# Embedding a vision tower's patches: the loads split four chunks and two, the identity in the second one's rows, the bias rows as a small transfer of their own

### What does this kernel compute?

```python
def _L0_tok_ref(x, W, b):
    patches = extract_patches(x, 16)                     # (32, 16, 768)
    return jnp.einsum('bnd,ed->bne', patches, W) + b     # (32, 16, 192)

h = _L0_tok_ref(x, L0_tok_W, L0_tok_b)
h = jnp.concatenate([jnp.broadcast_to(cls_tok, (h.shape[0], 1, h.shape[2])), h], axis=1)
h = h + _L0_attn_ref(_layernorm(h, axis=-1), ...)
h = h + _L0_ffn_ref(_layernorm(h, axis=-1), ...)
...
```

### What was edited?

- A new tile `first` holds the six chunks and, in the last 128 columns of each row, the identity. The old place of the chunks, `shared`, keeps only its later use.
- The first transfer brings chunks 0 to 3 and the last one chunks 4 and 5 together with the identity, in the same rows.
- Between them the pack `p_first` is issued. It has only the two rows with values, 2x260 floats in place of 128x388.
- The product of the bias rows stands behind chunk 3 and contracts over 2 rows in place of 128; the last chunk's product closes the sum. The gate's bias product in the mixtures uses the same two indicator rows.

```diff
+IN_CH_FIRST = 4
...
-    "p_tok": [("ind", 128, T), ("tokb", 128, D), ("ident", 128, 128)],
+    "p_first": [("ind", 2, T), ("tokb", 2, D)],
...
-        shared = sb("shared", [128, max(IN_CH * (D + T), CH * TAPS * KC)])
-        patches = shared[:, 0:IN_CH * (D + T)].rearrange("p (c w) -> p c w", c=IN_CH)
+        first = sb("first", [128, IN_CH * (D + T) + 128])
+        patches = first[:, 0:IN_CH * (D + T)].rearrange("p (c w) -> p c w", c=IN_CH)
+        ident = first[:, IN_CH * (D + T):]
+        shared = sb("shared", [128, CH * TAPS * KC])
...
-            half = IN_CH // 2
-            for f in range(2):
-                sp.dma_start(patches[:, f * half:(f + 1) * half, :],
-                             A["patches"][:, f * half:(f + 1) * half, :]).then_inc(patches_in[f], 16)
-            sp.dma_start(packs["p_tok"][:, :], A["p_tok"][:, :]).then_inc(packed["p_tok"], 16)
+            cut = IN_CH_FIRST * (D + T)
+            sp.dma_start(first[:, 0:cut], A["patches"][:, 0:cut]).then_inc(patches_in[0], 16)
+            sp.dma_start(packs["p_first"][0:2, :], A["p_first"][0:2, :]).then_inc(packed["p_first"], 16)
+            sp.dma_start(first[:, cut:], A["patches"][:, cut:]).then_inc(patches_in[1], 16)
...
                 for c in range(IN_CH):
-                    if c % (IN_CH // 2) == 0:
-                        pe.wait_ge(patches_in[c // (IN_CH // 2)], 16)
-                    pe.matmul(o, patches[:, c, D:D + T], patches[:, c, 0:D], start=(c == 0), stop=False)
-                pe.wait_ge(packed["p_tok"], 16)
-
-                pe.matmul(o, V["ind"], V["tokb"], start=False, stop=True).then_inc(tok_psum, 1)
+                    if c in (0, IN_CH_FIRST):
+                        pe.wait_ge(patches_in[c // IN_CH_FIRST], 16)
+                    last = pe.matmul(o, patches[:, c, D:D + T], patches[:, c, 0:D], start=(c == 0), stop=(c == IN_CH - 1))
+                    if c == IN_CH_FIRST - 1:
+                        pe.wait_ge(packed["p_first"], 16)
+
+                        pe.matmul(o, V["ind"][0:2, :], V["tokb"][0:2, :], start=False, stop=False)
+                last.then_inc(tok_psum, 1)
...
-                        pe.matmul(ps[0:T, G_BANK, 0:E], V["ind"], V[f"gwb{L}"], start=True, stop=False)
+                        pe.matmul(ps[0:T, G_BANK, 0:E], V["ind"][0:2, :], V[f"gwb{L}"][0:2, :], start=True, stop=False)
```

More of the change, by code:

```diff
@@ L281, in build_tower @@
         stored = sem("stored")
-        ident = V["ident"]
         def weights_of(U):
@@ L1297, in layout @@
     w = I["L0_tok_W"].reshape(D, 16, 16, 3).transpose(3, 1, 2, 0).reshape(IN_CH, 128, D)
-    patches = [np.ascontiguousarray(np.concatenate([w, pt[c].reshape(IN_CH, 128, T)], 2).transpose(1, 0, 2))
-               for c in range(CORES)]
-    ind = np.zeros((128, IMAGES, SEQ), f)
+    patches = [np.concatenate([np.concatenate([w, pt[c].reshape(IN_CH, 128, T)], 2).transpose(1, 0, 2).reshape(128, -1),
+                               np.eye(128, dtype=f)], 1) for c in range(CORES)]
+    ind = np.zeros((2, IMAGES, SEQ), f)
     ind[0, :, 1:] = 1
     ind[1, :, 0] = 1
-    S["ind"] = ind.reshape(128, T)
-    S["tokb"] = np.zeros((128, D), f)
+    S["ind"] = ind.reshape(2, T)
+    S["tokb"] = np.zeros((2, D), f)
     S["tokb"][0] = I["L0_tok_b"]
     S["tokb"][1] = I["cls_tok"].reshape(D)
-    S["ident"] = np.eye(128, dtype=f)
     S["wqkv0"] = chunks(np.concatenate([I["L0_attn_wq"].T, I["L0_attn_wk"].T, I["L0_attn_wv"].T], 1),
```

### What does the profiler show before the change?

How to read it: one execution, slowest core, us unless ns; L and a number is a source line. 1 busy time by engine, 2 the same in 40 slices (tenths; PEclk the granted TensorE clock), 3 DMA queues, 4 the chain that set the end, 5 groups by cost and what they waited for, 6 DMA issues and landing times.

```text
span 178.6 us, 3723 instructions; the slowest of 8 cores (177.9 to 178.6 us)
## 1 busy us (share of the span) xinstructions
PE 171.5 (96%) x1386; PEld 152.0 (85%) x1386; DVE 92.7 (52%) x357; ACT 67.4 (38%) x275; POOL 2.7 (2%) x11
## 2 busy tenths in 40 slices
PE   7999999999999999999999999999899999999993
PEld 4678899897679789889999999999688799899982
DVE  2067747569467866767546464655777620111011
ACT  3024128451221023128454647687212224434330
POOL 4000001000000000000000000000000000000000
DMA  5999999999999999500299997999700000000000
GB/s 143 236 317 325 324 333 320 338 342 316 336 346 333 336 332 355 191 0 0 51 299 285 320 324 272 322 304 285 282 0 6 0 0 4 0 0 0 6 0 12
DMA packets 6138, 35.69 MB, mean 200 GB/s; under 512 B 676, under 2 KB 1128, under 8 KB 5096
## 3 DMA queue, kind: packets, MB, share of 16 engines
q1 hardware_dynamic: 6120, 35.45, 60.9%
HBM read 35.39 MB, written 0.05 MB: 199 GB/s over the span
## 4 chain that ended last, share of the span: by engine, by line
PE 88%; DVE 5%; DMA 2%; issue 1%; ACT 1%; DVEq 0%
PE ps L633 23%; PE ps L600 21%; PE ps L636 13%; PE ps L369 10%; PE ps L364 3%; DMA shared<-patches_dram 2%; PE ps L378 2%; PE ps L560 2%; PE ps L432 2%; PE ps L455 2%; PE ps L476 2%; PE ps L407 1%; DVE st L898 1%; PE ps L526 1%; PE ps L492 1%
## 5 line engine op out<-in xcount | busy, mean ns | idle before, releaser
L600 PE MATMUL ps<-ring,actT 128*68 128x192 f32 x244 | 52.9, 327 | 1.1 <-DVE actT L1166 0.6
L633 PEld LDWEIGHTS ps<-xm,ring 128*128 128x128 f32 x392 | 50.9, 191 | 1.7 <-issue 0.6
L633 PE MATMUL ps<-xm,ring 128*128 128x68 f32 x392 | 50.9, 268 | 0.0
L369 PE MATMUL ps<-filler 128*128 128x256 bf16 x237 | 31.8, 281 | 1.7 <-POOL filler L852 1.1
L600 PEld LDWEIGHTS ps<-ring,actT 128*68 128x68 f32 x244 | 29.3, 141 | 4.8 <-DVE actT L1166 1.2
L636 PE MATMUL ps<-xlow,ring 128*128 128x136 f32 x196 | 29.8, 284 | 0.0
L369 PEld LDWEIGHTS ps<-filler 128*128 128x128 bf16 x237 | 23.2, 102 | 6.8 <-DVE mv L899 2.1
L636 PEld LDWEIGHTS ps<-xlow,ring 128*128 128x128 f32 x196 | 26.6, 190 | 0.5
L787 ACT ACTIVATE gate<-ps,bias_of 128x68 f32<-128x68 f32 x65 | 16.0, 317 | 21.1 <-PE ps L636 21.0
L1190 DVE SCALAR_TENSOR_TENSOR h<-ps,cw,h 68x192 f32<-68x192 f32 x22 | 9.0, 409 | 25.8 <-PE ps L600 25.8
L787 ACT ACTIVATE lin<-ps,bias_of 128x68 f32<-128x68 f32 x65 | 16.2, 336 | 0.0
(11 more groups left out here) (196 smaller groups left out, 161.3 us busy)
## 6 DMA issues: line engine op xcount, KB each, us to landing
ring<-W_dram SPq DMA_DIRECT2D x24, 864.0 KB, 24.8
ring<-W_dram SPq DMA_DIRECT2D x8, 1152.0 KB, 9.1
p_l<-p_l_dram SPq DMA_DIRECT2D x1, 955.0 KB, 10.1
p_l<-p_l_dram SPq DMA_DIRECT2D x1, 905.0 KB, 28.2
shared<-patches_dram SPq DMA_DIRECT2D x2, 390.0 KB, 4.7
p_l<-p_l_dram SPq DMA_DIRECT2D x1, 595.0 KB, 7.7
ring<-W_dram SPq DMA_DIRECT2D x1, 576.0 KB, 20.1
p_m<-p_m_dram SPq DMA_DIRECT2D x1, 368.0 KB, 8.8
```

Source lines behind the costliest of these rows:

```text
L369: pe.matmul(ps[:, bank, 0:256], filler[:, 0:128], filler[:, :], start=True, stop=True)
L600: last = pe.matmul(y_of(L, e), actT[:, U % ACT_BUFS, k * T:(k + 1) * T], wd[k], start=(b == 0), stop=(b == m["down"] - 1))
L633: pe.matmul(hid[:, i * T:(i + 1) * T], wu[i], xm[:, :], start=(i == 0), stop=False)
```

### How fast was the old version?

| | before |
|---|---|
| median of 3 runs | 180.52 us |
| profiled execution, its own time | 180.34 us |
| span of its slowest core (core 5) | 178.6 us |
| spans of the 8 cores | 177.9 to 178.6 us |
| TensorE busy, share of the span | 171.5 us, 96% |
| weight loads of TensorE | 152.0 us, 85% |
| VectorE busy | 92.7 us, 52% |
| ScalarE busy | 67.4 us, 38% |
| transfers, whole execution | 35.69 MB, mean 200 GB/s |
| chain that ended last | TensorE 88%, VectorE 5%, DMA 2% |

### Did it help?

Slower: a run takes 1.0% more time than it did.

| | before | after |
|---|---|---|
| median, 20 runs each | 181.19 us (180.39 to 182.83) | 183.75 us (180.95 to 212.63) |
| ratio, 95% interval | | 1.0105 (1.007 to 1.014) |
| profiled execution, its own time | 180.34 us | 183.78 us |
| spans of the 8 cores, profiled | 177.9 to 178.6 us | 177.9 to 182.0 us |

A forecast was written before the change was run, and what follows sets the result against it. The prediction took transfers to bound the first 8.5 us and one dependent chain the rest. An earlier last landing (-0.65 us) and two more records (+0.33) gave -0.32 us; likeliest 180.2 us, between 179.7 and 181.2 eight times in ten.

The forecast's parts named there:

- the last landing 0.65 us earlier: Embedding's loads: 846 KB moved in place of 974, so the last needed transfer lands near 7.0 in place of 7.66.
- two more records behind it: Embedding's end: four records behind the last landing where two stood, 0.16 us each, 0.33 us more.
- a core that stays at half pace: Embedding: longer pause keeps a core slow for fourteen records, about 1 us later, 181.5 us; no chance of its own.
- the one on the slow cores: Embedding, core 5: slow until about 6.6 us, fewer products in the slow stretch, ten fast ones after; end 0.2 us later.
- The price of the slow clock: Embedding: all fourteen records at the slow pace end that core about 1 us later, giving 181.5 us.
- two ordinary records: Embedding: a product counts as two records at 0.16 us each, with no extra for the bias product over 2 rows.
- The terms of the sum: Embedding: -0.65 us for the earlier last landing and +0.33 us for two more records, together -0.32 us.
- a shift in the embedding reaches the end unchanged: Behind the embedding: one dependent chain with hardly any transfer wait passes its gain or loss on one for one.

### Why was the prediction wrong?

**What was forecast.** 180.2 us, between 179.7 and 181.2; measured were 183.75 us against 181.19. The forecast let the loads decide (the last landing 0.65 us earlier, two more records behind it, -0.32 us) and left a core that stays at half pace (each product taking nearly twice as long) as a rival, at 1 us more.

**The main cause: TensorE at half clock until about 13 us on some of the cores, the slowest of which sets the time.** In the profile of the changed kernel the first transfer, now four chunks, lands at 5.0 to 5.3 us on four of the eight cores, 0.77 to 0.99 us after the constant products that keep TensorE busy have ended. These four are still at half pace when the bias product over 2 rows comes; one turns fast right behind it, and three stay slow until after 12 us. Two things must meet. 18 constant products in place of 14, nothing else, brought the changed kernel from 183.75 to 181.17 us. The bias product over 128 rows, 126 of them zeros written on the chip, brought it to 182.45, with none of 56 core spans at 181 us or more, where 34 of 152 had been. In the kernel before, with its old loads, 11 constant products gave 181.8 and 11 with a 2-row bias product 183.51. The long pause is no certain sign for a single core: in one profile three cores paused 0.87 to 1.10 us and were fast all the same.

**The step that failed** is the one on the slow cores. It took the time at which such a core turns fast, about 6.6 us, as fixed, so that a later first landing would only leave fewer products for the slow stretch and cost 0.2 us. The runs showed that the turn itself moves: to 8.7 us on one core and to between 12 and 13.5 us on three. The case that a core does not turn in time was named, but as a rival, and every outcome slower by over 0.2% together got a chance of 0.23. In 18 of 19 executions after, at least one core was at 180 us or more, against 9 of 35 executions of the kernel before. The trace before already showed one core at half pace until about 6.6 us and others turning at various times. The Trainium skill, "TensorE: Matmul & The Clock Gate", Part 1, says that "the default state is throttled, and activity releases the throttle". The traces agree: every core began at half pace, six records took 2.19 us on cores that had not yet turned fast and 1.19 on those that had, and they took the same 2.19 on a core that the profile shows at a granted clock of 0.50, the lower of the two levels (1.2 and 2.4 GHz); with the pause filled, the clock had risen before the bias product on all eight cores of the profile.

**The price of the slow clock was mis-sized**, at about 1 us, and counted for the fourteen records of the embedding alone. It was 3.4 us between the slowest cores of the two profiles, 0.54 of it not from the clock: 1.73 in the embedding, and 1.13 in the layernorm, where 17 constant products queued ahead of the transposes take 3.72 us at half pace and hold them up. At the fast clock they are hidden behind VectorE (2.42 us from their start to the transposes).

**The bias product was priced at two ordinary records**, and the two gate products that also went from 128 rows to 2 were not priced at all. At the fast clock each product over 2 rows costs about 0.24 us more than over 128. At the first gate the same work took 1.87 us in place of 1.63. In the embedding it took 1.92 us in place of 1.68 from the first chunk's product to the one behind the bias product (core 5 of the changed kernel with 18 constant products, against core 5 with the bias product over 128 rows). The weight loads show where the time goes: in the embedding they stop for 0.28 us ahead of the 2-row product and for 0.28 behind it. The two gates alone, cut to 2 rows in the kernel before with 18 constant products, took it from 180.71 to 181.26 us. The Trainium skill, "TensorE: Matmul & The Clock Gate", Part 3, "The mechanism", says that a weight load is pulled ahead of running products when it targets a row group that does not conflict with theirs, or the background weight buffer. The Trainium skill, "TensorEngine Tiling (Array Packing)", "Key Properties", says that a change of tiling mode drains TensorE. The traces show the pauses on both sides of products over 2, 8 and 16 rows; between a product over 96 rows and one over 128 the loads ran on (one ended at 12.81 us, the next began at 12.82). Which of the two rules is at work, if either, no run here tells.

**What held, in part by luck.** With 18 constant products and all products over 128 rows the kernel with the new loads took 180.4 us and the one with the old loads 180.71, 0.31 less where 0.32 was forecast. The two were timed beside different runs of the kernel before, and their ratios to it (0.9964 and 0.9977) have overlapping intervals, but the embedding's end moved too, from a mean of 7.94 us over the cores to 7.67. The terms of the sum did not hold as well as the sum. The last needed transfer landed 0.83 us earlier (6.58 in place of 7.41 us, means of the eight cores), not 0.65, and from there to the embedding's end it took 0.56 us more (1.09 in place of 0.53), not 0.33. That a shift in the embedding reaches the end unchanged held: from there to the end it took 170.3 to 170.5 us with either order of the loads, where the gates' products had 128 rows and the clock was fast.

**Left open.** Why the clock stays low behind a 2-row product was not found: it works on few rows and it brings two pauses in the weight loads (0.54 us each at half pace), and no run separates the two. Nor does any run show what decides whether a core with a long pause turns fast early or late.

### What carries over to other kernels?

When a transfer that TensorE waits for is made larger, count the pause it leaves in TensorE against the constant products that are to bridge it, on the core where it lands last, and lengthen them in the same edit. A contraction over a few rows is no saving on TensorE when its neighbours use all rows: 128 rows with zeros cost 0.24 us less here, and no transfer if the zeros are written on the chip. Constant products placed for the fast clock become the bottleneck at the slow one (17 of them took 3.72 us where VectorE needs 2.4), so a late rise of the clock costs more than the work it slows.

### What was not expected of the hardware?

- A product over 2 rows in place of 128 added 1.7 us (181.8 to 183.51) to a kernel whose cores were at the slow clock when it came, far more than its own length of 0.9 us.
- The profile's granted clock reads 1.00 on a core that has not yet reached the fast clock; it reads 0.50 only once a core has fallen back, as after a wait of 1.77 us. The length of a record (527 to 589 ns on a slow core against 326 on a fast one) tells the two apart in both cases.
- Eight cores with the same program turned fast anywhere between about 4 and 13.5 us, so the time is that of the unluckiest core: 34 of 152 core spans at 181 us or more were enough to reach 18 of 19 executions.
